# Attention and mixture-of-experts pipeline: a loop over batches on the engines, written out in full

## The chip, the cores and the metric

One Trainium2 chip, one core. The metric is the time of one execution of the kernel on the device, in microseconds (us), as the median of several runs.

## What is computed

The input `x` is (16, 256, 256): 16 batches of 256 tokens with 256 features. In short, with the shapes cut to what matters:

```python
def reference(x, ctx, query_mask, kv_mask, ...):
    # cross-attention: 16 heads of 16, 4 key/value heads, rotary positions
    x = x + xattn(layernorm(x), ctx, query_mask, kv_mask, w_q, w_k, w_v, w_out)
    return x + ffn(layernorm(x), ...)

def ffn(x, ...):
    xc = conv over 3 tokens, per feature;  x1 = x + silu(xc @ pw_w.T + pw_b)
    logits = x1 @ router_w.T + router_b
    top_v, top_i = top_k(logits, 2);       rw = weights of softmax(top_v) at top_i
    ye = silu(x1 @ expert_w[e].T + expert_b[e])   for 8 experts, 256x256 each
    moe_out = sum_e rw[e] * ye[e] @ out_w.T + out_b
    h = rmsnorm(x1 + moe_out) * norm_w
    return h + gelu(h @ ff_down_w.T + ff_down_b) @ ff_up_w.T + ff_up_b
```

The second softmax, the norms and all products are in float32 accuracy; the kernel gets it from tensors split into a high and a low part (`_hi`, `_lo`) and three matmuls each (`mm3`, L1140 to L1142).

## The kernel before

The weights stay in SBUF. The kernel is written engine by engine: each of the five engines has its own instruction stream, in an order written out by hand, and the streams meet only in counting semaphores. A tile of a batch passes through four stages, and the stages of four batches are in work at once: `body(b, p)` does, on each engine, the scores and the softmax of batch b (flag `A`), the projections and the rotary part of batch b+1 (`Fr`), the output projection, the convolution and the router of batch b-1 (`M1`), the experts of batch b-2 (`M2`), and the last addition of batch b-3 (`M3`). `p` is b's parity and picks one of two buffers. So there are 18 bodies, b from -1 to 16; at both ends some stages are missing, and `live()` leaves them out. Bodies 3 to 13 have every stage; body 14 lacks only the parts for batch b+2, the first layer norm and the keys.

Bodies -1 to 3 and 14 to 16 are written out in the program. Bodies 4 to 13 are a loop (`eng.Fori(4, B - 3, 2)`, L257) of two bodies, even and odd, run five times, on each engine for itself; the engines don't meet at its end.

Semaphores only count up, so a wait's value depends on the batch. `wait()` (L235) asks for `value` with `eng.wait_ge` (L239): in a written-out body `b` is a Python number and the value is a constant in the instruction; in the loop it is computed in a register, as `CHUNKS * b + c + 1` for the score chunk c. In the built program these computations stand as `REGISTER_ALU` (one operation) or `ISA` (several fused into one) ahead of the instruction that waits, and when an instruction has several waits, some of them hang on such a register instruction. The two looped bodies together hold 73 + 10 of them on VectorE (DVE), 56 + 9 on ScalarE (ACT), 52 + 10 on TensorE (PE), 16 + 11 on GpSimd (POOL) and 6 + 9 on SyncE (SP), of 262, 207, 571, 109 and 66 instructions (a TensorE matmul counted once, without its weight load).

What the prediction's steps touch:

- L905, VectorE: the third product of the rotary part of the keys, the third instruction of each body. Its starts are the marks between bodies here.
- L834, VectorE: the low part `onT_lo`; then L1140 to L1142 on TensorE, the output projection into `g`; then L967 on VectorE, `x1 = g + xres`, which waits for four semaphores.
- L842, VectorE: maxima over the scores in `sc`, eight a body; L1008 and L1009 make of them the rows `mx_t`.
- L1419 on TensorE transposes `mx_t`; L578 on ScalarE copies it to `mT`; L726 sends `mT` by DMA into `q_stack`; with it L1192 on TensorE computes the transposed scores, two chunks in PSUM at a time, and L574 on ScalarE takes their exponential, which frees the chunk for the next L1192.
- L1045, VectorE: `h`, which needs `rstd` from GpSimd (L496), which needs the squares of ScalarE (L755).
- SyncE sends the loads and the pieces of `q_stack` and `k_stack` ahead, a batch earlier than they are used.

```python
            if M1:
                wait(dve, "att_mm", m1 + 1)
                wait(dve, "xres_in", 16 * (m1 + 1))
                wait(dve, "hx_ready", m1 - 1)
                wait(dve, "xn2_ready", 2 * (m1 - 1))
                v.tensor_tensor(flat(x1[:, o]), g_bank[1], flat(xres), ALU.add).then_inc(S["x1_ready"], 1)
```

Of the kernel before, what the change touches and what calls it, by code (L numbers as in the profile page):

```python
# [18 lines left out]
B, T, D = 16, 256, 256  # L19
# [57 lines left out]
def build(nc, a, out):  # L77
# [11 lines left out]
    with ctx:  # L89
# [159 lines left out]

        def pipeline(eng, body):  # L250

            for b in (-1, 0, 1, 2, 3):
                body(b, b % 2)
            with eng.Fori(4, B - 3, 2) as b:  # L257
                body(b, 0)
                body(b + 1, 1)
            for b in (B - 2, B - 1, B):  # L260
                body(b, b % 2)

        def w(part, which):
# [23 lines left out]
        def _(sp):  # L287
# [53 lines left out]
            def body(b, p):  # L341
# [38 lines left out]
                if isinstance(b, int) and b == -1:  # L380
                    bias_stack()

            pipeline(sp, body)
            sp.wait_ge(S["y_ready"], LAST)
            sp.dma_start(out[LAST - 1], y).then_inc(S["out_done"], 16)
# [7 lines left out]
        def _(pool):  # L393
# [137 lines left out]
            def drain():  # L531
                for q in range(NT):
# [14 lines left out]
                                    gl_hi[:, q * P:(q + 1) * P].bitcast(F32), ALU.subtract).then_inc(S["gl_lo_ready"], 1)  # L547

            pipeline(pool, body)
            drain()  # L550

        @block.scalar
        def _(act):
# [86 lines left out]
            def body(b, p):  # L641
# [145 lines left out]
                if M2:  # L787
# [6 lines left out]
                    copy(gl_hi, gl, "gl_hi_ready")  # L794

            pipeline(act, body)
            drain()

# [747 lines left out]
```

## Time and profile before

| | |
|---|---|
| median of 3 runs | 785.66 us (785.74, 780.27, 785.66) |
| the profiled execution, its own time | 776.34 us |
| its span, first to last instruction | 774.5 us |
| instructions in the span | 13914 |
| TensorE busy | 677.0 us, 87% |
| VectorE busy | 537.6 us, 69% |
| ScalarE busy | 456.1 us, 59% |
| GpSimd busy | 265.1 us, 34% |

The profile is one execution. It lists each engine's instructions in order of time; the idle time ahead of one stands in brackets with what ended it. PEld is TensorE's weight load, beside PE, its matmuls. Register, branch and semaphore instructions aren't counted as busy; their time is in the idle time of the engine. A row names what an instruction writes and reads by the program's names (`work` is a buffer that many tensors share).

### The profile page before, as it was taken

What the parts mean: (1) busy time and instruction counts of PE and PEld (TensorE: products, weight loads), DVE (VectorE), ACT (ScalarE), POOL (GpSimd) and SP (SyncE); (2) the same over time, 40 slices, a digit from 0 to 9 for tenths busy, and PEclk for the clock granted to TensorE, in tenths of its full rate; (3) what the DMA queues carried; (4) which work ended last, traced back from release to release, by engine and by line L of the source; (5) the groups of instructions that cost most, each with busy time, mean ns of one, the idle gap of its engine ahead of it and who ended that gap; (6) DMA issues with size and microseconds to landing.
All of it is one profiled execution on the core that took longest, in us unless ns stands there. A gap on an engine that the chain in (4) does not pass through costs nothing.

```text
span 774.5 us, 13914 instructions
## 1 busy us (share of the span) xinstructions
PE 677.0 (87%) x4232; PEld 467.8 (60%) x4232; DVE 537.6 (69%) x1129; ACT 456.1 (59%) x728; POOL 265.1 (34%) x441
## 2 busy tenths in 40 slices
PE   3367689999999999999999999999989998888895
PEld 3324456665757666675757666675757665565674
DVE  6394669686876859686877869686877868483553
ACT  1334355757565665657575665657575666657543
POOL 4452141524234251524234251524243252313132
PEclk9558599999999999999999999999999999999996
DMA  4741213131221213131221213131322203000000
GB/s 134 192 94 37 50 38 57 36 70 38 55 55 38 39 50 52 37 69 36 55 52 38 39 48 52 47 59 36 57 49 39 40 23 48 23 16 1 14 15 14
DMA packets 48946, 37.63 MB, mean 49 GB/s; under 512 B 7856, under 2 KB 40016, under 8 KB 48784
## 3 DMA queue, kind: packets, MB, share of 16 engines
q1 hardware_dynamic: 47552, 36.56, 21.9%
q10 hardware_dynamic: 1360, 0.66, 0.4%
q8 instruction: 17, 0.28, 0.2%
q14 instruction: 17, 0.14, 0.1%
HBM read 16.98 MB, written 4.21 MB: 27 GB/s over the span
## 4 chain that ended last, share of the span: by engine, by line
PE 29%; issue 23%; DVE 20%; POOL 11%; ACT 6%; DMA 4%; SPq 1%; DVEq 1%; POOLq 1%; ACTq 0%
DVE mx L842 8%; DMA q_stack<-mT 4%; PE e L1140 4%; DVE work L858 3%; PE sc L1192 3%; PE e L1142 3%; PE e L1141 3%; DVE work L999 3%; ACT work L574 3%; PE g L1207 3%; POOL hot L517 2%; POOL work L526 2%; PE sc L1175 2%; PE g L1140 2%; PE e L1145 2%
## 5 line engine op out<-in xcount | busy, mean ns | idle before, releaser
L842 DVE TENSOR_REDUCE mx<-sc 128x4 f32<-128x1024 f32 x128 | 151.9, 1219 | 14.0 <-PE sc L1175 13.8
L574 ACT ACTIVATE work<-sc 128x1024 f32<-128x1024 f32 x128 | 123.7, 1021 | 8.0 <-PE sc L1192 7.3
L567 ACT ACTIVATE work<-e 128x512 f32<-128x512 f32 x120 | 71.1, 593 | 78.5 <-PE e L1145 77.6
L1140 PE MATMUL e<-w_hi,u_hi 128*128 128x512 f32 x240 | 103.9, 433 | 0.0
L1142 PE MATMUL e<-w_hi,u_lo 128*128 128x512 f32 x240 | 95.2, 397 | 0.0
L1141 PE MATMUL e<-w_lo,u_hi 128*128 128x512 f32 x240 | 94.2, 393 | 0.0
L1192 PE MATMUL sc<-q_stack,k_stack 99*128 99x512 bf16 x256 | 71.0, 389 | 21.2 <-DMA q_stack<-mT 10.6
L858 DVE SCALAR_TENSOR_TENSOR work<-work,rw 128x256 f32<-128x256 f32 x210 | 87.0, 479 | 3.6 <-ACT work L567 3.5
L1175 PE MATMUL sc<-k_stack,q_stack 97*128 97x256 bf16 x512 | 77.1, 286 | 8.9 <-DVE mx L842 8.2
L1207 PE MATMUL g<-work,v_aug 128*32 128x512 f32 x512 | 68.9, 610 | 3.2 <-ACT work L574 3.1
L1175 PEld LDWEIGHTS sc<-k_stack,q_stack 97*128 97x128 bf16 x512 | 49.7, 101 | 27.3 <-DVE mx L842 16.4
L1145 PE MATMUL e<-bias_rows,ones_b 128*128 128x512 bf16 (+1 forms) x180 | 63.8, 355 | 0.0
L473 POOL TENSOR_TENSOR cv_lo<-work,cv_hi 128x512 fp32r<-128x512 f32 x16 | 20.4, 1278 | 125.6 <-ACT cv_hi L578 125.6
L1192 PEld LDWEIGHTS sc<-q_stack,k_stack 99*128 99x128 bf16 x256 | 19.7, 98 | 68.3 <-ACT work L574 39.4
L1142 PEld LDWEIGHTS e<-w_hi,u_lo 128*128 128x128 f32 x240 | 45.1, 188 | 10.6
L483 POOL TENSOR_TENSOR work<-z,work 128x512 f32<-128x512 f32 x16 | 18.9, 1180 | 92.5 <-DVE work L1023 92.5
L1140 PEld LDWEIGHTS e<-w_hi,u_hi 128*128 128x128 f32 x240 | 45.4, 189 | 6.2
L1141 PEld LDWEIGHTS e<-w_lo,u_hi 128*128 128x128 f32 x240 | 45.5, 190 | 5.7
L834 DVE TENSOR_TENSOR hT_lo<-e,hT_hi 128x512 fp32r<-128x512 f32 x30 | 20.7, 691 | 37.4 <-ACT hT_hi L578 37.4
L578 ACT ACTIVATE onT_hi<-g 128x512 fp32r<-128x512 f32 x16 | 9.6, 597 | 54.3 <-PE g L1151 54.3
L1045 DVE SCALAR_TENSOR_TENSOR work<-e,rstd,norm_w 128x256 f32<-128x256 f32 x30 | 13.2, 480 | 38.5 <-POOL rstd L496 38.5
L1145 PEld LDWEIGHTS e<-bias_rows,ones_b 128*128 128x128 bf16 x180 | 17.3, 96 | 33.9 <-issue 32.6
(228 smaller groups left out, 1667.4 us busy)
## 6 DMA issues: line engine op xcount, KB each, us to landing
q_stack<-qk_t SPq DMA_DIRECT2D x186, 64.0 KB
xin<-in_x_tok SPq DMA_DIRECT2D x16, 256.0 KB, 3.1
ctxin<-in_ctx_T SPq DMA_DIRECT2D x16, 256.0 KB, 3.2
xres<-in_x_tok SPq DMA_DIRECT2D x16, 256.0 KB, 3.9
out_y<-work SPq DMA_DIRECT2D x15, 256.0 KB, 2.0
k_stack<-qk_t SPq DMA_DIRECT2D x96, 32.0 KB
work<-in_w_experts SPq DMA_DIRECT2D x1, 2048.0 KB, 9.3
rope_q<-in_rope_q SPq DMA_DIRECT2D x1, 512.0 KB, 3.8
```

The costliest lines, as they stand in the source:

```text
L567: s.activation(ys[:, e % 4].rearrange("p a d -> p (a d)"), e_bank[e % 2], ACT.Silu).then_inc(S["ys_ready"], 1)
L574: s.activation(probs[:, r % 2, 2 * (c % 2):2 * (c % 2) + 2].rearrange("p g n -> p (g n)"), sc[c % 2], ACT.Exp).then_inc(S["exp_ready"], 1)
L842: v.tensor_reduce(mx[:, q, R * g:R * g + R], sc[(c + 1) % 2].rearrange("p (r n) -> p r n", r=R), axis=AX.X, op=ALU.max).then_inc(S["max_re ...
L858: v.scalar_tensor_tensor(acc[:, q], src, weight, acc[:, q], ALU.mult, ALU.add).then_inc(S["comb_step"], 1)
L999: v.scalar_tensor_tensor(cv[:, k], z[:, k, tap:T + tap], conv_w[:, k, tap:tap + 1], cv[:, k], ALU.mult, ALU.add).then_inc(S["conv_step"], 1)
L1140: t.matmul(dst, l_hi, r_hi, start=start, stop=False)
L1141: t.matmul(dst, l_hi, r_lo, start=False, stop=False)
L1142: return t.matmul(dst, l_lo, r_hi, start=False, stop=stop)
L1145: return t.matmul(dst, ones_b, bias_rows[:, at:at + n], start=False, stop=stop)
L1175: last = t.matmul(sc[(c + 1) % 2][:, r * T:(r + 1) * T], q_stack[0:S_ROWS, p, R * g + r, q * P:(q + 1) * P], k_stack[0:S_ROWS, p, g], star ...
L1192: last = t.matmul(sc[c % 2][:, i * 512:(i + 1) * 512], k_stack[0:ST_ROWS, p, g, kt * P:(kt + 1) * P], q_stack[0:ST_ROWS, p, R * g + 2 * ha ...
L1207: last = t.matmul(g_bank[half][32 * g:32 * g + 32], v_aug[:, p, kt, g], probs[:, r % 2, g], start=(kt == 0), stop=(kt == NT - 1))
```

## The change

All 18 bodies are written out on every engine, and `b` is a Python number in each.

```diff
         def pipeline(eng, body):
 
-
-
-
-
-            for b in (-1, 0, 1, 2, 3):
-                body(b, b % 2)
-            with eng.Fori(4, B - 3, 2) as b:
-                body(b, 0)
-                body(b + 1, 1)
-            for b in (B - 2, B - 1, B):
+            for b in range(-1, B + 1):
                 body(b, b % 2)
```

Every line behind it moves up by 8: L967 is now L959. The computing instructions of each engine and their order stay. The programs of the five engines grow from 4358 instructions to 8179 (TensorE 2125 to 4132, DVE 877 to 1593, ACT 689 to 1280, POOL 407 to 736, SP 260 to 438), again with a matmul counted once.

VectorE, a looped body before, from the last addition of batch b-3 (L914) to the start of the second layer norm's statistics (L972):

```order
L239 REGISTER_ALU
L239 ISA [waits hx_ready,up_mm]
L914 TENSOR_TENSOR work<-e,work 128x512 [waits out_done]
L239 ISA
L842 TENSOR_REDUCE mx<-sc 128x4 [waits m_ready,m_step,s_mm]
L239 REGISTER_ALU
L842 TENSOR_REDUCE mx<-sc 128x4 [waits s_mm]
L834 TENSOR_TENSOR onT_lo<-g,onT_hi 128x512 [waits onT_hi_ready,att_mm]
L239 REGISTER_ALU [waits att_mm]
L239 REGISTER_ALU [waits hx_ready,xres_in]
L967 TENSOR_TENSOR x<-g,xres 128x512 [waits xn2_ready]
L972 BN_STATS st<-x 128x6 [waits ln2_mv,x1_ready]
```

The same place now:

```order
L906 TENSOR_TENSOR work<-e,work 128x512 [waits out_done,hx_ready,up_mm]
L834 TENSOR_REDUCE mx<-sc 128x4 [waits m_ready,m_step,s_mm]
L834 TENSOR_REDUCE mx<-sc 128x4 [waits s_mm]
L826 TENSOR_TENSOR onT_lo<-g,onT_hi 128x512 [waits onT_hi_ready,att_mm]
L959 TENSOR_TENSOR x<-g,xres 128x512 [waits hx_ready,xn2_ready,xres_in,att_mm]
L964 BN_STATS st<-x 128x6 [waits ln2_mv,x1_ready]
```

Six register instructions are gone, and the wait for `att_mm` hangs on no register instruction any more. On ScalarE, a looped body before, from the copy to `mT` to the first two exponentials and the copy behind them:

```order
L239 REGISTER_ALU [waits mT_mm]
L578 ACTIVATE mT<-g 32x256 [waits m_rows_in]
L726 DMA q_stack<-mT 2x16x256 [waits mT_ready,q_stack_in]
L728 ACT_TABLE_LOAD
L733 ACTIVATE work<-g,pw_b 128x256 [waits u_ready,pw_mm]
L733 ACTIVATE work<-g,pw_b 128x256
L239 ISA
L239 ISA [waits st_mm]
L574 ACTIVATE work<-sc 128x1024 [waits pv_mm]
L239 REGISTER_ALU
L574 ACTIVATE work<-sc 128x1024 [waits pv_mm,st_mm]
L578 ACTIVATE hT_hi<-e 128x512 [waits hT_lo_ready,dn_mm,cT_mm]
```

Now:

```order
L570 ACTIVATE mT<-g 32x256 [waits m_rows_in,mT_mm]
L718 DMA q_stack<-mT 2x16x256 [waits mT_ready,q_stack_in]
L720 ACT_TABLE_LOAD
L725 ACTIVATE work<-g,pw_b 128x256 [waits u_ready,pw_mm]
L725 ACTIVATE work<-g,pw_b 128x256
L566 ACTIVATE work<-sc 128x1024 [waits pv_mm,st_mm] x2
L570 ACTIVATE hT_hi<-e 128x512 [waits hT_lo_ready,dn_mm,cT_mm]
```

The wait for `mT_mm` hung on a register instruction ahead of the copy and is now at the copy itself; three register instructions ahead of the exponentials are gone.

## Rows read from the trace of the kernel before

**Rows 1.** The page: TensorE's busy time, and its granted clock in 40 equal slices.

```profile
PE 677.0 (87%) x4232; PEld 467.8 (60%) x4232; DVE 537.6 (69%) x1129; ACT 456.1 (59%) x728; POOL 265.1 (34%) x441
...
PEclk9558599999999999999999999999999999999996
```

**Rows 2.** Stretches: length, busy (count) of PE, PEld, DVE, ACT, POOL, clock, DMA share, GB/s.

```profile
150.00:194.00 44.00, 41.83 (x276) 29.45 (x275) 33.25 (x72) 29.08 (x48) 15.63 (x26) 1.00 0.23 48
194.00:628.00 434.00, 406.14 (x2637) 283.03 (x2637) 323.15 (x690) 278.48 (x449) 154.93 (x260) 1.00 0.23 47
```

**Rows 3.** VectorE in order of time, body 3: start, length, instruction, [idle before, releaser].

```profile
150.63 0.41 DVE L905 TENSOR_TENSOR rk<-e,rope_k 32x256 f32<-32x256 f32 x1
...
160.12 0.69 DVE L967 TENSOR_TENSOR x<-g,xres 128x512 f32<-128x512 f32 x1 [1.79 <-PE g L1142]
...
173.42 0.19 DVE L1009 SCALAR_TENSOR_TENSOR mx_t<-mx,mx_t 128x32 bf16<-128x32 f32 x1
...
185.68 0.48 DVE L1045 SCALAR_TENSOR_TENSOR work<-e,rstd,norm_w 128x256 f32<-128x256 f32 x1 [2.21 <-POOL rstd L496]
...
193.67 0.41 DVE L905 TENSOR_TENSOR rk<-e,rope_k 32x256 f32<-32x256 f32 x1
```

**Rows 4.** The same five marks of body 9, in the loop.

```profile
411.03 0.42 DVE L905 TENSOR_TENSOR rk<-e,rope_k 32x256 f32<-32x256 f32 x1
...
420.86 0.69 DVE L967 TENSOR_TENSOR x<-g,xres 128x512 f32<-128x512 f32 x1 [2.05 <-PE g L1142]
...
434.04 0.19 DVE L1009 SCALAR_TENSOR_TENSOR mx_t<-mx,mx_t 128x32 bf16<-128x32 f32 x1
...
446.55 0.48 DVE L1045 SCALAR_TENSOR_TENSOR work<-e,rstd,norm_w 128x256 f32<-128x256 f32 x1 [2.40 <-POOL rstd L496]
...
454.59 0.41 DVE L905 TENSOR_TENSOR rk<-e,rope_k 32x256 f32<-32x256 f32 x1
```

**Rows 5.** The first four of these marks in body 14, behind the loop.

```profile
628.20 0.41 DVE L905 TENSOR_TENSOR rk<-e,rope_k 32x256 f32<-32x256 f32 x1
...
637.74 0.69 DVE L967 TENSOR_TENSOR x<-g,xres 128x512 f32<-128x512 f32 x1 [1.79 <-PE g L1142]
...
651.02 0.19 DVE L1009 SCALAR_TENSOR_TENSOR mx_t<-mx,mx_t 128x32 bf16<-128x32 f32 x1
...
663.27 0.48 DVE L1045 SCALAR_TENSOR_TENSOR work<-e,rstd,norm_w 128x256 f32<-128x256 f32 x1 [3.32 <-POOL rstd L496]
```

**Rows 6.** ScalarE and TensorE's weight loads in body 3, from the maxima to the scores.

```profile
173.99 0.37 ACT L578 ACTIVATE mT<-g 32x256 bf16<-32x256 bf16 x1 [0.16 <-PE g L1419]
...
176.71 0.11 PEld L1192 LDWEIGHTS sc<-q_stack,k_stack 99*128 99x128 bf16 x2 [0.83 <-DMA q_stack<-mT]
...
178.44 0.11 PEld L1192 LDWEIGHTS sc<-q_stack,k_stack 99*128 99x128 bf16 x2 [0.48 <-ACT work L574]
```

**Rows 7.** The same three instructions in body 9.

```profile
434.69 0.37 ACT L578 ACTIVATE mT<-g 32x256 bf16<-32x256 bf16 x1 [0.28 <-PE g L1419]
...
437.49 0.11 PEld L1192 LDWEIGHTS sc<-q_stack,k_stack 99*128 99x128 bf16 x2 [0.99 <-DMA q_stack<-mT]
...
439.30 0.11 PEld L1192 LDWEIGHTS sc<-q_stack,k_stack 99*128 99x128 bf16 x2 [0.56 <-ACT work L574]
```

**Rows 8.** VectorE's first instruction of body 8 (after the branch) and of body 9.

```profile
366.79 0.42 DVE L903 TENSOR_TENSOR rk<-e,rope_k 64x256 f32<-64x256 f32 x1 [0.26 <-PE e L1339]
...
410.14 0.42 DVE L903 TENSOR_TENSOR rk<-e,rope_k 64x256 f32<-64x256 f32 x1 [0.15 <-PE e L1339]
```

**Rows 9.** DMA queues from 150 to 194 us (two lines), from 280 to 633 us (all).

```profile
q8 instruction: 2, 0.03, 0.3%
q14 instruction: 2, 0.02, 0.1%
...
q1 hardware_dynamic: 21573, 15.90, 22.1%
q10 hardware_dynamic: 272, 0.13, 0.1%
```

## The prediction

> **What bounds the kernel now.** I read the granted clock first, since nothing said of a stretch holds if it changes there, then the marks of the bodies on VectorE, then the idle time ahead of single instructions in a looped and in a written-out body. TensorE is busy for 677.0 us of 774.5, and its clock is at its full 2.4 GHz in all slices but a few at the start and the last [rows 1]; from 150 us to 628 us it is 1.00 [rows 2]. But TensorE isn't saturated in the pipeline, and neither is any other engine: from 194 to 628 us, all of it loop, PE is busy for 406.1 us of 434, VectorE for 323.2, ScalarE for 278.5 [rows 2]. The rest goes in short hand-overs that lie one behind the other. Body 9 shows them: the product into `g` has to end before VectorE's L967 starts, after 2.05 us of idle time [rows 4], and the scores in PSUM go back and forth between TensorE and ScalarE [rows 7]. So a body's length is a chain through all engines, and anything that makes one hand-over longer by 0.1 us counts, if it lies on that chain.
>
> How long a body is: the starts of L905 on VectorE are 193.67 us for body 4 and 628.20 us for body 14 [rows 3, 5]. Between them lie the ten looped bodies: 434.53 / 10 = 43.45 us each. Body 3 is written out and has every stage; it takes from 150.63 to 193.67 us, 43.04 us [rows 3]. The before-kernel thus holds, in itself, a sample of what the change makes of the other ten.
>
> **The change, part by part.** It takes away (1) the register instructions ahead of the waits, (2) the branch at the end of an iteration, five times, and the entry; it adds (3) instructions that have to be loaded.
>
> (1) The trace has no row for a register instruction; what it costs on the chain is read from the same stretches of body 3 and body 14 (constants) and body 9 (registers). From L905 to L967: 9.49 and 9.54 us against 9.83 [rows 3 to 5]. I take 9.52 for a body with constants. The row of L967 says where: idle for 1.79 us before it with constants, in both bodies, for 2.05 us in the loop. One of the four waits, that for `att_mm`, hangs on a register instruction, and another register instruction follows it before L967 can start; a third stands on TensorE before the product. That is 0.26 of the 0.31 us.
>
> From L967 to L1009: 13.30 and 13.28 us against 13.18. It is longer with constants, by 0.11. VectorE gets to this stretch earlier, and I read it so that it waits there for others: this part of the gain is given back. I take 13.29.
>
> From L1009 to L1045: 12.26 and 12.25 us against 12.51. Three hand-overs show it. From L1009 to ScalarE's copy to `mT` it is 173.99 - 173.42 = 0.57 us against 0.65, with 0.16 us of idle time before it against 0.28; from the copy to the first transposed scores 2.72 against 2.80; from these to the next 1.73 against 1.81, where TensorE waits 0.48 us for ScalarE against 0.56 [rows 6, 7]. Three times 0.08 is 0.24 of the 0.25 us. I take 12.26.
>
> From L1045 to the next L905: 7.99 us in body 3 against 8.04 [rows 3, 4]. Both have something of part (2) in them.
>
> (2) Body 8 begins behind a taken branch, and VectorE is idle for 0.26 us before its first instruction; body 9 begins in the middle of an iteration, and there it is 0.15 us [rows 8]. So a branch costs 0.11 us, and it is on the chain: body 9, which ends in one, takes 454.59 - 411.03 = 43.56 us, 0.11 over the mean of 43.45. Without it the last stretch of body 9 would be 7.93 us. For body 3, the entry to the loop may cost the same, and then 7.88 is left, or nothing, and then it is 7.99. I take 7.94.
>
> The sum for a body with constants is 9.52 + 13.29 + 12.26 + 7.94 = 43.01 us, against 43.45. That is 0.44 us less, 4.4 us in ten bodies. With some 0.1 us for the entry behind body 3 it is 4.5 us, the value I take. Bounds: if body 3's 43.04 stands as it is, 0.41 a body, 4.1 us. By the smallest value of each stretch, 9.49 + 13.28 + 12.25 + 7.88 = 42.90, it is 0.55 a body and 0.1 for the entry, 5.6 us. From the other side, should body 3 be short only since it follows a body without the last addition, just the four taken branches and the entry are saved: 0.5 us. Against that speaks body 14, which lies behind the loop, has ten full bodies ahead of it, and has the same 9.54, 13.28 and 12.25.
>
> (3) The instructions come by DMA. From 150 to 194 us, body 3, the two queues for instructions carried 2 packets each; from 280 to 633 us, most of the loop, there is no instruction queue in the list at all [rows 9]. Written out, the ten bodies will have what body 3 has, some 20 packets more on each queue. The cost is in body 3's 43.04 us already, and I add nothing. A packet's time: 0.3% of 16 engines' 44 us is 2.1 us for two on the first queue, 1.06 us each, and 0.1% for two on the other is 0.35 us each. They are hidden while an engine's next instructions are there before it needs them, and while no packet lies ahead of a transfer on the chain. The transfer on the chain is that of `mT`: TensorE is idle for 0.83 us in body 3 until it lands, for 0.99 us in the loop [rows 6, 7]. SyncE's transfers are issued a batch ahead, and its register instructions, 15 in two bodies, are hidden by that.
>
> The span goes from 774.5 to 770.0 us and the profiled execution's own time from 776.34 to 771.8. The runs take longer than the profiled execution, with a median of 785.66; nothing in the change touches what they have more, so the same 4.5 us come off there: 781.2 us, or 0.6% less. Faster or slower by under 1% (7.9 us) is about what a measurement of this kernel can't tell from no change.
>
> **The rivals.** First, nothing to be seen: the hand-overs get shorter, but the time comes back at the next wait, as it does in the second stretch, and only the branches are saved, 0.5 us: 785.2 us. For it: 0.11 of 0.31 us is given back at once. Against it: bodies 3 and 14 kept the rest.
>
> Second, slower, by instruction loading. A body loads 2 x 1.06 + 2 x 0.35 = 2.8 us of packets. If each of them is waited for, by an engine that has run out of instructions or behind a packet ahead of `mT`, ten bodies lose 28 us and gain 4.5: 809 us. It becomes slower than before once more than 0.45 us a body is waited for, and by over 1% from 1.24 us a body. For it: the loop had no such packets, and VectorE and ScalarE will need theirs while SyncE's large transfers run. Against it: body 3 loaded as much and was shorter than any mean of the loop. If half of a body's packets were waited for, the time would be 795 us.
>
> Third, faster by more: at each branch the engine has to load what it jumps to. If one packet of 1.06 us were waited for at each of the four taken branches and at the entry, 5.3 us more would be saved, 775.9 us in all, over 1% faster. Against it, and nearly enough: no instruction packet was moved from 280 to 633 us [rows 9], and the branch costs 0.11 us. The Trainium skill has this as a rule: a taken branch whose target lies outside the two pages at hand has to wait for the page by DMA (Runtime: NRT & Kernel Launch, Instruction fetch mechanics). VectorE's two looped bodies have 262 instructions, a little more than the 256 that the page gives for one such page. The trace doesn't show the rule at work here: the loop stayed at hand.
>
> **How the numbers follow.** The forecast as worked out, 0.74; nothing to be seen, 0.12; slower by loading, 0.09, half of it by over 1%; faster by the branches' loads, 0.05. The runs before lie 5.5 us apart (780.27 to 785.74), more than the whole gain; if the median of the changed kernel's runs falls at the lower end of such a spread, it is 780.27 - 4.5 = 775.8 us, and reads as over 1% faster. I give that 0.12 of the forecast's 0.74. So: faster 0.17, within 1% 0.78, slower 0.05. The range goes from 775.0 us, the low end of the spread with a gain of 5.6 us, to 786.0, no gain and the upper end of the spread.
>
> **What would show it.** Right: the starts of the third rotary product (L897 then) lie 43.0 us apart from body 3 on up to body 14, with no change from odd to even bodies; the idle time before L959 is 1.79 us in every body, that before the copy to `mT` 0.16, that of TensorE for ScalarE in the second transposed scores 0.48; the first instruction of each body has 0.15 us or less before it. The first instruction queue has some 37 packets. Wrong, by loading: single bodies of 44 us or more, with idle time on one engine that no other engine ends, near an instruction packet. Wrong, nothing to be seen: a body of 43.4 us with idle times that moved to another row. Wrong, faster by more: a body under 42.9 us.

## The result, and the profile after

| | before | after |
|---|---|---|
| median, of 22 runs each | 782.06 us | 776.93 us |
| lowest run | 778.58 us | 771.46 us |
| ratio, 95% interval | | 0.9933 [0.9911, 0.9956] |
| profiled execution, own time | 776.34 us | 781.74 us |
| its span | 774.5 us | 779.9 us |
| instructions in the span | 13914 | 12820 |

The changed kernel is faster by 0.67% (0.44 to 0.89%), some 5.2 us of 782. Two of its 22 runs, 784.68 and 816.33 us at a lower granted clock, count in the median (776.1 us without them) but not in the ratio. The forecast was 4.5 us, 0.6%, and "within 1%". Its absolute figure, 781.2 us, is 4.3 us above the median after: it started from the median of three runs, 785.66 us, and that of 22 is 782.06.

The profiled execution after is 5.4 us *longer* than that of before. So the two spans must not be compared as a whole; the stretches have to be. From the page after: busy times, granted clock, instruction queues, and the chain by engine:

```profile
PE 680.4 (87%) x4232; PEld 469.6 (60%) x4232; DVE 535.9 (69%) x1129; ACT 457.5 (59%) x728; POOL 266.3 (34%) x441
...
PEclk9557699999999999999999999999999999999978
...
q8 instruction: 34, 0.56, 0.3%
...
q14 instruction: 32, 0.26, 0.1%
...
PE 34%; DVE 21%; issue 18%; POOL 10%; DMA 7%; ACT 5%; SPq 3%; POOLq 1%; DVEq 0%; ACTq 0%
```

TensorE, VectorE and ScalarE are busy for what they were before, to 3.4 us [rows 1]; no computing work has gone. The two instruction queues carried 34 and 32 packets, 17 and 17 before. In the chain "issue", which is waiting that no row explains, has 18% of the span; it had 23%. Next two stretches, with the columns of [rows 2]; the first is body 3, the second bodies 4 to 13 less 0.15 us:

```profile
157.40:200.40 43.00, 40.74 (x266) 28.38 (x266) 32.34 (x69) 28.07 (x46) 15.62 (x26) 1.00 0.25 49
200.40:630.00 429.60, 407.09 (x2641) 283.51 (x2640) 323.14 (x690) 280.25 (x450) 156.39 (x260) 1.00 0.24 48
```

The pipeline has its full clock, and PE is busy for 407.1 us of 429.6; before it was 406.1 of 434 [rows 2]. The marks of VectorE (L897 is the L905 of before) give its length: body 3 begins at 157.43, body 14 at 630.15 us.

```profile
157.43 0.42 DVE L897 TENSOR_TENSOR rk<-e,rope_k 32x256 f32<-32x256 f32 x1
...
630.15 0.42 DVE L897 TENSOR_TENSOR rk<-e,rope_k 32x256 f32<-32x256 f32 x1
```

From body 3 to body 14 it is 472.72 us, against 477.57 [rows 3, 5]: 4.85 less, 4.78 of it in the ten bodies of the loop. Ahead of body 3 lie 157.43 us against 150.63, and behind the start of body 14 are 149.8 us against 146.3. 6.8 - 4.85 + 3.5 is the 5.4 us by which this span is longer. The code of both ends was written out before, too. A second execution of the changed kernel (run `e4_after_again` below) shows what is chance; its span is 770.8 us.

Its start takes 152.2 us and its end 146.3, close to before. From its body 3 to its body 14 it is 472.40 us, 0.3 less than in the first execution. Body 0, the first with scores, took 38.6 us in the first execution and 32.4 in this one. In the first, TensorE's clock was at 0.50 (1.2 GHz) through 30 to 50 us. In this one it was 0.56 and 0.61 in the two halves of that stretch. In all the profiled kernels of this case body 0 took between 31.0 and 38.6 us.

Now body 9 after, the stretches of [rows 4]. The first instruction of a body (L895), the marks, then the copy to `mT` and two weight loads of the transposed scores on the other engines:

```profile
414.64 0.42 DVE L895 TENSOR_TENSOR rk<-e,rope_k 64x256 f32<-64x256 f32 x1 [0.25 <-PE e L1331]
...
415.54 0.42 DVE L897 TENSOR_TENSOR rk<-e,rope_k 32x256 f32<-32x256 f32 x1
...
425.00 0.69 DVE L959 TENSOR_TENSOR x<-g,xres 128x512 f32<-128x512 f32 x1 [1.79 <-PE g L1134]
...
438.27 0.19 DVE L1001 SCALAR_TENSOR_TENSOR mx_t<-mx,mx_t 128x32 bf16<-128x32 f32 x1
...
450.51 0.88 DVE L1037 SCALAR_TENSOR_TENSOR work<-e,rstd,norm_w 128x256 f32<-128x256 f32 x2 [2.22 <-POOL rstd L488]
...
458.39 0.42 DVE L897 TENSOR_TENSOR rk<-e,rope_k 32x256 f32<-32x256 f32 x1
```

```profile
438.84 0.37 ACT L570 ACTIVATE mT<-g 32x256 bf16<-32x256 bf16 x1 [0.16 <-PE g L1411]
...
441.54 0.55 PEld L1184 LDWEIGHTS sc<-q_stack,k_stack 99*128 99x128 bf16 x4 [0.81 <-DMA q_stack<-mT]
...
443.27 0.11 PEld L1184 LDWEIGHTS sc<-q_stack,k_stack 99*128 99x128 bf16 x2 [0.48 <-ACT work L566]
```

The idle time before L959 is 1.79 us (2.05 in [rows 4]); that before the copy is 0.16 (0.28 in [rows 7]); TensorE's wait for ScalarE is 0.48 (0.56 in [rows 7]). From L1001 to the copy it is 438.84 - 438.27 = 0.57 us, as in body 3 before [rows 6]. One row is not as forecast: VectorE is idle for 0.25 us before L895 in every body but one, no less than behind a branch before [rows 8].

The instruction queues from 280 to 633 us, where before had none [rows 9]:

```profile
q8 instruction: 18, 0.29, 0.4%
q14 instruction: 16, 0.13, 0.2%
```

The mean of bodies 4 to 13, stretch by stretch, in all kernels of this study (us; between the starts of the third rotary product, `x1`, the second row of maxima, `h`, and the next third rotary product):

| kernel | to `x1` | to `mx_t` | to `h` | to next | body |
|---|---|---|---|---|---|
| before | 9.79 | 13.17 | 12.52 | 7.98 | 43.45 |
| forecast for after | 9.52 | 13.29 | 12.26 | 7.94 | 43.01 |
| after | 9.46 | 13.28 | 12.35 | 7.88 | 42.97 |
| after, again (e4) | 9.46 | 13.30 | 12.32 | 7.87 | 42.95 |
| e1, registers, no repetition: bodies 4 to 11 | 9.79 | 13.17 | 12.48 | 7.95 | 43.40 |
| e2, constants, loops run once | 9.46 | 13.31 | 12.28 | 7.88 | 42.93 |
| e3, loop, three waits asked last | 9.64 | 13.28 | 12.48 | 7.98 | 43.39 |
| e5, constants, three waits asked last | 9.62 | 13.19 | 12.40 | 7.87 | 43.08 |
| e6, loop, three waits on the instruction | 9.49 | 13.37 | 12.44 | 7.99 | 43.30 |
| e7, constants, ScalarE's program shifted | 9.47 | 13.29 | 12.32 | 7.87 | 42.94 |
| e8, constants, low parts | 9.54 | 13.29 | 12.34 | 7.80 | 42.97 |
| e9, loop, many waits on the instruction | 9.54 | 13.29 | 12.41 | 7.93 | 43.17 |

The two executions of the changed kernel differ by 0.02 us in the mean of a body (its single bodies by up to 0.13). So I read a difference of 0.05 in such a mean, where the interval of a whole time is 1.8 us wide to either side. Except for after and e4, each kernel has one profiled execution.

### The profile page after: what moved, and what is told of

Read it like the earlier page. It is cut to its first block, busy times and chain, and to the rows that moved or that the text cites. A ratio compares the mean times of both kernels' runs of the same rounds, so it can differ in the third digit from the quotient of the medians.

```text
span 779.9 us, 12820 instructions
## 1 busy us (share of the span) xinstructions
PE 680.4 (87%) x4232; PEld 469.6 (60%) x4232; DVE 535.9 (69%) x1129; ACT 457.5 (59%) x728; POOL 266.3 (34%) x441
## 4 chain that ended last, share of the span: by engine, by line
PE 34%; DVE 21%; issue 18%; POOL 10%; DMA 7%; ACT 5%; SPq 3%; POOLq 1%; DVEq 0%; ACTq 0%
DVE mx L834 9%; PE e L1132 5%; DMA q_stack<-mT 5%; PE e L1134 4%; PE e L1133 4%; DVE work L991 3%; PE sc L1167 3%; PE sc L1184 3%; PE g L1199 3%; ACT work L566 3%; DVE work L850 2%; POOL hot L509 2%; PE e L1137 2%; POOL work L518 2%; PE g L1132 2%
## 5 line engine op out<-in xcount | busy, mean ns | idle before, releaser
L451 POOL TENSOR_TENSOR qk_r<-qk,qk_t 128x768 f32<-128x768 f32 x16 | 26.4, 1649 | 34.1 <-ACT qk_t L570 34.1
```

Of the source, the lines that this page charges most:

```text
L451: g.tensor_tensor(qk_r, qk, qk_t[0], ALU.subtract).then_inc(S["r1_ready"], 1)
```

## The experiments

**Is it the registers, the branch, or the repeated code?** `e1_one_trip` keeps the loop's registers, but runs the loop once, with eight bodies in it; nothing is repeated and no branch is taken within.

```diff
-            with eng.Fori(4, B - 3, 2) as b:
-                body(b, 0)
-                body(b + 1, 1)
-            for b in (B - 2, B - 1, B):
+            with eng.Fori(4, 6, 2) as b:
+                for k in range(8):
+                    body(b + k, k % 2)
+            for b in range(12, B + 1):
```

> Bodies 4 to 11 lie one behind the other in a loop that is run once: no branch is taken in them, their instructions are all loaded anew, but every wait's value still comes from a register. Theory (registers on the chain): a body of 43.45 - 0.05 = 43.4 us, since only the share of the branches is saved; idle before the addition x1 stays near 2.05 us, before the copy to mT 0.28. Bodies 12 and 13, constants, take 43.0. Rival A (it was the branch, or the loop as such): a body of 43.0 us already. Rival B (loading instructions costs something): bodies over 43.5 us.

Ratio 1.0004 [0.998, 1.0027], 779.74 us beside 780.08. VectorE and ScalarE in body 9 (registers) and body 12 (constants) of this one execution:

```profile
410.18 0.42 DVE L905 TENSOR_TENSOR rk<-e,rope_k 32x256 f32<-32x256 f32 x1
...
419.99 0.69 DVE L967 TENSOR_TENSOR x<-g,xres 128x512 f32<-128x512 f32 x1 [2.05 <-PE g L1142]
...
433.81 0.37 ACT L578 ACTIVATE mT<-g 32x256 bf16<-32x256 bf16 x1 [0.26 <-PE g L1419]
...
540.27 0.41 DVE L905 TENSOR_TENSOR rk<-e,rope_k 32x256 f32<-32x256 f32 x1
...
549.82 0.69 DVE L967 TENSOR_TENSOR x<-g,xres 128x512 f32<-128x512 f32 x1 [1.79 <-PE g L1142]
...
563.70 0.37 ACT L578 ACTIVATE mT<-g 32x256 bf16<-32x256 bf16 x1 [0.16 <-PE g L1419]
```

Both kinds of body stand in one straight piece of code. With registers a body takes (540.27 - 193.07) / 8 = 43.40 us and `x1` is idle for 2.05 us; with constants bodies 12 and 13 take 42.99 and 42.95, and it is 1.79. The same bodies, 4 to 11, take 43.48 us on average before and 42.97 after. So taking the repetition away gave 0.08 us a body, and the registers hold the other 0.43 of 0.51. Half of the 0.08 lies in the last stretch, where the change from odd to even bodies is gone. And the code is loaded here, 13 and 14 instruction packets from 280 to 540 us, without a cost to be seen.

Nor is that half the branch itself. From the end of the product for the first rotary product to VectorE's start on it (L903) the trace before has 0.13 us in the bodies behind a branch and 0.04 in the others; the trace models the ends of matmuls, so I read only the differences. VectorE had taken its branch in time: ahead of body 8 the branch starts at 365.94 us, the instruction behind it at 366.26, and the engine was computing the low part before it up to 366.54; the product ends only behind that. What the body behind the branch has is another place for the wait: there it hangs on a register instruction, which ends 0.05 us before L903 starts. In e1 no body of the loop but the first has it, and the time is 0.04 in all of those. `e9_all_on_instr` below keeps the branches, moves the wait to the instruction, and has 0.04 in every body.

**The loop's edge alone.** `e2_const_fences` has constants, and each pair of bodies in a loop run once. In the trace that is a register move, an addition and a comparison with a branch, which isn't taken back, on each engine for each pair.

```diff
-            for b in range(-1, B + 1):
+            for b in (-1, 0, 1, 2, 3):
                 body(b, b % 2)
+            for b in range(4, B - 3, 2):
+                with eng.Fori(0, 1, 1):
+                    body(b, 0)
+                    body(b + 1, 1)
+            for b in (B - 2, B - 1, B):
```

> Constants in every wait, but each pair of bodies from 4 to 13 stands in a loop of one trip, so every engine has a jump ahead of each pair, a register add and a compare behind it. Theory: a body without an edge is 42.95 us; the edge costs 0.1 us where it is on the chain, so a pair takes 86.0 us against 85.9 in the changed kernel, and 86.9 in the kernel before. Rival A (the branch, not the registers): 86.9 us for a pair. Rival (a jump breaks the loading of instructions): an edge costs 1 us or more, a pair 87 us or more, and the idle time stands before the first instruction behind the jump.

One run, 778.46 us. The span has 75 instructions more than after, these three on five engines for five pairs; of a jump ahead, which was expected too, the trace shows none. Marks of bodies 9 and 10 (L903 is their line):

```profile
409.75 0.42 DVE L903 TENSOR_TENSOR rk<-e,rope_k 32x256 f32<-32x256 f32 x1
...
452.64 0.41 DVE L903 TENSOR_TENSOR rk<-e,rope_k 32x256 f32<-32x256 f32 x1
```

42.89 us, and 42.90 from there to the next, with a fence at the end of body 9: such a fence costs nothing to be seen. This is not a branch that is taken back to earlier code; that one is bounded by the 0.08 us of e1.

**The place of the register instruction.** In the kernel before, the wait for `att_mm` is the first asked for and hangs on a register instruction with others (a semaphore instruction, in even bodies a register instruction too) behind it. `e3_waits_last` asks for it last, and so for `mT_mm` (copy to `mT`) and `onT_lo_ready` (projection).

```diff
-                    wait(dve, "att_mm", m1 + 1)
                     wait(dve, "xres_in", 16 * (m1 + 1))
                     wait(dve, "hx_ready", m1 - 1)
                     wait(dve, "xn2_ready", 2 * (m1 - 1))
+                    wait(dve, "att_mm", m1 + 1)
```

> The loop as before, with registers, but at three places the wait that ends last is asked for last: att_mm at x1 on VectorE, onT_lo_ready at the output projection on TensorE, mT_mm at the copy to mT on ScalarE. So no register instruction stands between its release and the instruction. Theory (what costs is a register instruction behind the last release, not the number of them): idle before x1 from 2.05 to 1.80-1.85 us, before the copy to mT from 0.28 to 0.16; a body of 43.2 us instead of 43.45, since a part comes back in the second stretch; in all 2.5 us less, a ratio of 0.997. Rival (their number costs, since the sequencer can't keep up): the idle times and the body stay at 2.05, 0.28 and 43.45.

Ratio 1.0007 [0.9974, 1.0039]: no gain to be seen, a body of 43.39 us where 43.2 was expected, and the idle times at `x1` and at the copy are not as expected. `x1` in body 3 (constants), then `x1` and the copy in body 9:

```profile
161.54 0.69 DVE L967 TENSOR_TENSOR x<-g,xres 128x512 f32<-128x512 f32 x1 [1.95 <-PE g L1142]
...
421.89 0.69 DVE L967 TENSOR_TENSOR x<-g,xres 128x512 f32<-128x512 f32 x1 [1.95 <-PE g L1142]
...
435.80 0.37 ACT L578 ACTIVATE mT<-g 32x256 bf16<-32x256 bf16 x1 [0.31 <-PE g L1419]
```

No register instruction stands behind the wait now, and `x1` still waits for 1.95 us, and for as long in body 3, where there never was a register. The built program tells why. A group of several waits stands as one that the instruction itself carries and others on semaphore instructions ahead of it, and in these kernels the one asked *first* is the instruction's own, where no register instruction comes between. Asked last, `att_mm` hangs on a semaphore instruction. Its release is what all wait for, and behind it that instruction has to end, and then `x1` itself has to start. So my first theory, an instruction too many behind the wait, was too narrow; the new one: what counts is whether the last release hangs on the instruction that does the work, or on a semaphore or register instruction ahead.

These instructions have rows of their own in the trace. VectorE's of L239 ahead of `x1` in body 9 of the kernel before, from 420.60 to 420.85 us (duration in ns three times, then first and last start):

```profile
L239 DVEq ALU_OP  x1: 45/45/45, 420.7 to 420.7; - x1
L239 DVEq EVENT_SEMAPHORE  x1: 50/50/50, 420.8 to 420.8; - x1
```

They run one behind the other, some 0.05 us apart, between the release and `x1` at 420.86. From the end of the product to the start of `x1` the traces have 0.04 us with constants (after). In e3 they have 0.11 in even bodies, where a semaphore instruction with one wait stands between, and 0.14 in odd ones, where it has two. In the kernel before they have 0.23 in odd bodies (a register and a semaphore instruction) and 0.29 in even ones (with a second register instruction). The idle time of 1.79 to 2.05 us also holds the start of the product on TensorE, which is why it differs by more: the projection's weights wait for 0.58 us with constants, 0.65 in e3 and 0.66 before.

**That theory without any register.** `e5_const_waits_last` is the same edit in the changed kernel, constants throughout.

> The changed kernel, all constants, but asked for in the other order at the three places: now the release that comes last hangs on a semaphore instruction ahead of x1, of the output projection and of the copy to mT, and no longer on these themselves. Theory (what costs is where the last release hangs; the register is only how it got there): idle before x1 1.95 us instead of 1.79, before the projection's weights 0.65 instead of 0.585, before the copy to mT 0.22 instead of 0.16, and a body of 43.15 us instead of 42.95, in all some 2 us more than the changed kernel. Rival (register instructions cost as such): with constants the order is worth nothing, 42.95 us.

Ratio 0.9961 [0.9925, 0.9998]. Body 9:

```profile
418.06 0.19 PEld L1132 LDWEIGHTS g<-w_hi,onT_hi 128*128 128x128 f32 x1 [0.64 <-issue]
...
419.88 0.69 DVE L959 TENSOR_TENSOR x<-g,xres 128x512 f32<-128x512 f32 x1 [1.93 <-PE g L1134]
...
433.70 0.37 ACT L570 ACTIVATE mT<-g 32x256 bf16<-32x256 bf16 x1 [0.22 <-PE g L1411]
```

The idle times are as expected: 0.64 for 0.58 us at the projection, 1.93 to 1.95 for 1.79 at `x1`, 0.22 for 0.16 at the copy. The 0.16 us at `x1` hold the 0.06 of the projection; 0.10 are its own. So 0.16 + 0.06 = 0.22 us were put in. The body is 0.10 to 0.13 us longer than in the two executions of after, where 0.20 was expected: about half was given back, 0.10 of it in the stretch behind `x1`, which is shorter (13.19 for 13.28), as it had been before. The rival, nothing at all, is out.

**And with registers.** `e6_regs_on_instr` has the loop, and *more* register instructions: at the three places one more is computed right ahead of the last-asked wait, which takes the earlier waits along, so that the last release is left for the instruction.

```diff
+        def anew(b, add):
+            return b + add if isinstance(b, int) else (b * 4) // 4 + add
...
-                    wait(dve, "att_mm", m1 + 1)
                     wait(dve, "xres_in", 16 * (m1 + 1))
                     wait(dve, "hx_ready", m1 - 1)
                     wait(dve, "xn2_ready", 2 * (m1 - 1))
+                    wait(dve, "att_mm", anew(b, 0))
```

VectorE ahead of `x1` in a looped body then:

```
L239 REGISTER_ALU [waits hx_ready,xres_in]
L239 REGISTER_ALU [waits xn2_ready]
L971 TENSOR_TENSOR x<-g,xres 128x512 [waits att_mm]
```

> The loop with registers, and one to three register operations more at each of the three places, put so that the release that comes last hangs on x1, on the projection's first matmul and on the copy to mT themselves. Theory: the idle times become those of the constants, 1.79, 0.585 and 0.16 us, although there are more register instructions, and a body takes 43.2 us instead of 43.45: 0.2 to 0.3 us less, the rest of the 0.5 being at places left as they were and at the loop's edge. Rival (their number costs): idle times of 2.05 us and more, 0.66 and 0.28, a body of 43.45 or longer.

Ratio 0.9971 [0.9941, 1.0]; body 9:

```profile
419.88 0.19 PEld L1144 LDWEIGHTS g<-w_hi,onT_hi 128*128 128x128 f32 x1 [0.59 <-DVE onT_lo L838]
...
421.62 0.69 DVE L971 TENSOR_TENSOR x<-g,xres 128x512 f32<-128x512 f32 x1 [1.79 <-PE g L1146]
...
435.01 0.19 DVE L1013 SCALAR_TENSOR_TENSOR mx_t<-mx,mx_t 128x32 bf16<-128x32 f32 x1
...
435.58 0.37 ACT L582 ACTIVATE mT<-g 32x256 bf16<-32x256 bf16 x1 [0.24 <-PE g L1423]
...
440.12 0.11 PEld L1196 LDWEIGHTS sc<-q_stack,k_stack 99*128 99x128 bf16 x2 [0.57 <-ACT work L578]
```

`x1` has its 1.79 us, the projection 0.59, with registers all about. The copy's idle time fell only from 0.28 to 0.24 us, but it counts from the end of ScalarE's instruction before. From the maxima (L1013) to the copy it is 435.58 - 435.01 = 0.57 us, what it is with constants, and 0.65 before: the whole of the gain is there. The body is 43.30 us, 0.155 less than before and 0.1 more than expected. These three places are a third of the gain. TensorE's wait for ScalarE is still 0.57 us; nothing was done about that place.

**More places.** `e9_all_on_instr` does the same at the exponentials, the expert copies, the copy behind the output product, the first rotary product and `h` too; a helper asks the wait for the last release at the end, with its value computed anew.

> The loop with registers stays, with some more register instructions than before (VectorE 75 + 12 in two bodies, ScalarE 30 + 39, TensorE 50 + 12), but besides the three places of the run with the last release on the instruction (x1, projection, copy to mT) it now hangs on the instruction also at the exponentials of the transposed scores, the expert copies, the copy behind the output product, the first maxima behind the keys and h. Theory (what the last release hangs on decides): the looped bodies come down from 43.30 us in that run to 43.0-43.15, the time is 0.5% below before, some 778 us beside 782, and TensorE's idle time before the second transposed scores goes from 0.56 to about 0.48. Rival A (the number of register instructions in a chain counts too, by how long they take to run): the bodies stay at 43.25 or more and the idle time at 0.54 or more. Rival B (only the three places matter, the rest is the loop's edge and slack): 43.2-43.3 with an idle time of 0.48 that is given back in the next stretch.

776.95 us beside 780.66, ratio 0.9953 [0.9926, 0.998]. Body 9, with the marks (L913) at its ends:

```profile
412.48 0.41 DVE L913 TENSOR_TENSOR rk<-e,rope_k 32x256 f32<-32x256 f32 x1
...
420.32 0.19 PEld L1144 LDWEIGHTS g<-w_hi,onT_hi 128*128 128x128 f32 x1 [0.58 <-DVE onT_lo L843]
...
422.05 0.69 DVE L973 TENSOR_TENSOR x<-g,xres 128x512 f32<-128x512 f32 x1 [1.79 <-PE g L1146]
...
435.90 0.37 ACT L590 ACTIVATE mT<-g 32x256 bf16<-32x256 bf16 x1 [0.17 <-PE g L1424]
...
440.41 0.11 PEld L1196 LDWEIGHTS sc<-q_stack,k_stack 99*128 99x128 bf16 x2 [0.48 <-ACT work L586]
...
455.63 0.41 DVE L913 TENSOR_TENSOR rk<-e,rope_k 32x256 f32<-32x256 f32 x1
```

Each of the idle times is now that of a body with constants: 0.58, 1.79, 0.17, 0.48. The body is 43.15 us (mean 43.17), a little over the 43.0 to 43.15 expected, and below what both rivals named. With 75 + 12, 30 + 39 and 50 + 12 register instructions still there, the loop has 0.28 of the 0.48 us. Part of the last 0.20 can be placed. ScalarE's `top_th`, which waits for GpSimd's `top_d`, was left as it was. In body 9 of after, then of e9:

```profile
451.98 0.20 ACT L755 ACTIVATE top_th<-top_d 128x2 f32<-128x2 f32 x1 [0.85 <-POOL top_d L494]
...
449.29 0.20 ACT L772 ACTIVATE top_th<-top_d 128x2 f32<-128x2 f32 x1 [1.03 <-POOL top_d L516]
```

From the end of `top_d` to `top_th` it is 0.03 us with constants and 0.11 in all looped bodies before and in e9, where a register instruction holds the wait; the exponential behind it starts 0.24 us after `top_d` with constants, 0.33 in e9. The last stretch of e9 is 7.93 us, against 7.88. No run moved this wait, so its worth isn't shown, and the rest of the 0.20 stays open: other waits that I didn't rearrange, or the time that register instructions take where an engine never waits. A kernel with the registers computed but no wait on them was not tried.

**Does loading cost anything anywhere?** After, body 6 takes 43.26 us and 43.24 again in e4, and no other body over 43.1 in either one. ScalarE's table load behind the copy to `mT` in bodies 6 and 7 of after:

```profile
311.07 1.28 ACT L720 ACT_TABLE_LOAD   x1 [1.06 <-issue]
...
354.01 1.28 ACT L720 ACT_TABLE_LOAD   x1 [0.74 <-ACT mT L570]
```

and VectorE's last low part in bodies 4 and 5:

```profile
241.87 0.69 DVE L826 TENSOR_TENSOR xT_lo<-g,xT_hi 128x512 fp32r<-128x512 f32 x1 [1.33 <-ACT xT_hi L570]
...
284.50 0.69 DVE L826 TENSOR_TENSOR xT_lo<-g,xT_hi 128x512 fp32r<-128x512 f32 x1 [0.98 <-ACT xT_hi L570]
```

0.30 and 0.35 us more than in other bodies, at the same place in both executions, where nothing in the traces releases them later. If an engine waits there for its next instructions, the place is one in its program and moves with it. `e7_act_shift` puts 40 more instructions (semaphore increments, which nobody waits for) ahead of ScalarE's pipeline, and leaves VectorE alone.

```diff
+            for _ in range(40):
+                act.sem_inc(S["act_pad"], 1)
```

> The changed kernel with 40 semaphore instructions more ahead of ScalarE's pipeline, so that its stream is cut into loads at other places. Both profiles of the changed kernel have the table load behind the copy to mT of body 6 late, with 1.06 us before it instead of 0.74 to 0.76, and it is the 448th instruction in ScalarE's stream, a multiple of 64. Theory (the border of a load costs 0.3 us): body 6 is as short as the others there (0.74 to 0.76), and some other instruction of ScalarE, 40 earlier, is 0.3 us late. Rival (something of body 6): 1.06 us again in body 6. VectorE's late instruction in body 4 (1.33 instead of 0.98 us before the low part of xT), whose stream isn't shifted, stays.

The same two places, ScalarE's in body 6 and VectorE's in body 4:

```profile
307.84 1.28 ACT L720 ACT_TABLE_LOAD   x1 [0.76 <-ACT mT L570]
...
238.93 0.69 DVE L828 TENSOR_TENSOR xT_lo<-g,xT_hi 128x512 fp32r<-128x512 f32 x1 [1.33 <-ACT xT_hi L570]
```

ScalarE's delay in body 6 has gone, and body 6 takes 42.93 us; VectorE's stands. So ScalarE's delay hung on what stands where in its stream, and not on body 6. The other half of the expectation failed: no instruction of ScalarE in bodies 4 to 13 is 0.3 us late in this execution, so a new place wasn't found. The mean of the bodies is the same, 42.94 us.
**A repeat, and a version that might be faster.** `e4_after_again` is the changed kernel once more.

> The changed kernel once more, for what differs from one execution to the next. Theory: the pipeline repeats to 0.05 us a body (42.97 us, mean of bodies 4 to 13), and what differs is the start, body 0 above all, which took 38.6 us in the profile after and 31.4 us before. If body 0 is near 31 us here, its 7 us are chance; if it is 38 us again, the change made the start slower. A body 6 of 43.26 us again would be a cost of loading at a fixed place, 42.97 chance.

It is in the table above: 772.67 us, bodies as long to 0.02 us, another start. Body 0 took 32.4 us for 38.6, so that was chance, and body 6 took 43.24 again, so that is a fixed place.

`e8_hi_first` uses the finding in the changed kernel: `lo_part` has two waits, and the one for the low part's operand came second though it is the last to be released, so it hung on a semaphore instruction. It is asked first now, at five places.

```diff
-                    wait(dve, "ow_mm", m2 + 1)
-                    lo_part(hT_lo, e_bank[1], hT_hi, "hT_hi_ready", m2, "hT_lo_ready")
+                    lo_part(hT_lo, e_bank[1], hT_hi, "hT_hi_ready", m2, "hT_lo_ready", [("ow_mm", m2 + 1)])
```

> The changed kernel, and at VectorE's five low parts the wait for the high part is asked for first, so that it hangs on the instruction; in the changed kernel it hangs on a semaphore instruction ahead of it, and the instruction holds a wait that is long over. Theory: 0.1 to 0.16 us less idle time before each low part that VectorE waits for (the low parts of cT, hT, xT and u), of which two or three lie on the chain: a body of 42.5 to 42.7 us instead of 42.95, 3 to 5 us less than the changed kernel, a ratio to the kernel before of 0.988. Rival: the low parts aren't on the chain, or it makes no difference there, 42.95 us and 0.993.

The two `hT_lo` of body 8 (L828); in after they have 1.02 and 1.56 us of idle time:

```profile
395.23 0.69 DVE L828 TENSOR_TENSOR hT_lo<-e,hT_hi 128x512 fp32r<-128x512 f32 x1 [0.95 <-ACT hT_hi L570]
...
405.40 0.69 DVE L828 TENSOR_TENSOR hT_lo<-e,hT_hi 128x512 fp32r<-128x512 f32 x1 [1.49 <-ACT hT_hi L570]
```

0.07 us less before each, where 0.1 to 0.16 was expected: the semaphore instruction held one wait here, and two at `x1` in e5. The body is as long as before the edit, 42.97 us: the last stretch is 0.08 shorter, the first of the next body 0.07 longer. The expected 42.5 to 42.7 was wrong. (VectorE's delay of 0.35 us in body 4 is gone here, ScalarE's in body 6 stands.) The time was 773.25 us, ratio 0.9896 [0.9852, 0.994]. It overlaps with that of after, [0.9911, 0.9956], and six runs carry it; as the bodies have the same length, I don't call it a faster version.

## Why the prediction was right, and where its reasons weren't

The sum was right: 4.4 us were forecast for the ten bodies, and 4.8 were saved (5.0 in the second execution). That a body came within 0.04 us is in part luck: the first and the last stretch were said 0.06 too long each, the third 0.09 too short. The working held because before contains written-out bodies, and the change makes the others like them; that needed no knowledge of why they are shorter.

The reasons, by the prediction's steps:

- Step (1), register instructions ahead of the waits: the places were right, and each of the idle times came out to 0.02 us. The mechanism was said too simply, and the trace does have rows for these instructions. A register instruction ahead of an instruction costs nothing to be seen there if the last release isn't hung on it (e6: one more register instruction at `x1`, 1.79 us). With no register at all, semaphore instructions that carry the last releases bring the idle time at `x1` to 1.95 us, 0.10 at `x1` itself and 0.06 at the projection (e3's body 3, e5). Only the 0.10 us from there to 2.05 needed the registers.
- The 0.11 us given back in the second stretch were read rightly (13.28 after for 13.29), and e5 shows it the other way round.
- The third stretch came out at 12.35 and 12.32 us, not 12.26. 0.03 of that is body 6 with its late table load. Two of the three hand-overs were as said, 0.57 and 0.48 us in every body. The third, 2.72 us for 2.80 from the copy to the transposed scores, was no gain: it is 2.69 to 2.81 in the looped bodies before and 2.69 to 2.82 in after and e4 (body 6 apart). Body 3 and body 9 had been read at its two ends. The two that are real make 0.16 us, and 12.52 - 0.16 = 12.36. What varies is when `mT` lands: TensorE's idle time before it was from 0.81 to 0.93 us in ten of the bodies, with 1.21 in body 6 and 1.50 in body 14.
- Step (2) was right in size and wrong in its cause. "A branch costs 0.11 us, and it is on the chain" was read from the idle time before one instruction, 0.26 against 0.15 us. VectorE's branch is over before the engine is free (see e1). What costs is the wait for the product, which hangs on a register instruction in the bodies behind a branch: 0.13 us from the product's end for 0.04, so 0.09 in five of ten bodies, 0.45 us for the 0.5 that were said. e9 shows it: with the same branches it has 0.04 in every body, and its bodies that end in a branch have 7.88 us in the last stretch, what a body with constants has. The idle time alone doesn't tell, since it counts from the end of VectorE's instruction before: after has no branch and 0.25 in that row, e9 has 0.15 in most bodies and is longer. Also the 7.94 us for the last stretch was a middle between 7.88 and 7.99; the lower end was right, as after holds 7.88.
- Step (3), loading costs nothing: right to within 0.03 us a body. Fewer packets came than said, 34 and 32 on the two queues where 37 were forecast, and single late instructions of 0.3 us exist, which the sum had not allowed for.

The rivals. "Nothing to be seen" is out: it would have left a body at 43.4 us, and it is 42.97. "Slower by loading" is out: 18 + 16 packets within 280 to 633 us, and the one body in ten that shows a delay is 0.3 us longer. "Faster by the branches' loads" is out: taking the repeated branch away in e1 gave 0.08 us a body, and no instruction packet moved in the loop before [rows 9]. Of the rule from the Trainium skill on a taken branch that waits for its page (Runtime: NRT & Kernel Launch, Instruction fetch mechanics) no run here shows a case: the loop's code stayed at hand.

## What to carry to other kernels

Of several waits on one instruction, hang the one that is released last on the instruction itself, by the order in which they are asked for; look into the built program. It was worth 0.06 to 0.10 us at a hand-over here, and nothing in e8, where the time came back at the next wait; in e5 about half came back. Read it from the release to the start of the instruction, since the idle time also holds when the engine got there and what an engine ahead took. The loop on the engines with waits computed in registers cost 1.1% of this chain (0.48 of 43.45 us), at most a tenth of it for the branch, and more than half of it could be had with the loop kept. And where the gain is under 1%, read the length of the repeated stretch, not the span: the start alone moved that by 5.3 us between two executions of one kernel.

## What the runs showed of the hardware

- A last release on a semaphore instruction ahead, and not on the instruction itself, costs 0.06 us on TensorE (0.64 for 0.58, e5) and on ScalarE (0.63 for 0.57 from the maxima to the copy, e5). On VectorE it costs 0.07 with one wait on that instruction (e8, and e3's even bodies) and 0.10 with two (e5).
- On a register instruction it costs 0.08 us on TensorE (0.66 for 0.58) and ScalarE (0.65 for 0.57), 0.09 on VectorE at the first rotary product, and 0.19 or 0.25 at `x1`, where one or two further instructions follow it (before).
- A taken branch on VectorE, 0.3 us from its start to that of the next instruction, costs nothing to be seen where the engine is still computing (before, e9).
- In a straight program, single instructions start 0.3 us late, the same ones in two executions (after, e4); 40 instructions put ahead did away with one such delay (e7).
- The start up to body 3, where TensorE's clock changes between its two levels, took 157.4 and 152.2 us in two executions of the same program (after, e4), and 150.0 to 157.4 in all kernels here, whose starts compute the same.
